# A vision tower on one core: the opening chain of small operations rearranged between ScalarE, VectorE and TensorE

### What is the reference?

```python
h = tok(blocks, x)                       # mean squared distance of 1024 patches (64 pixels) to 512 blocks
h = h + attn(layernorm(h), w_qkv, w_proj, b_proj)      # linear attention, 16 heads of 32
h = h + ffn(layernorm(h), sign(up_weight), sign(down_weight), ...)   # relu, hidden width 2048

def tok(blocks, uf):                     # uf: the image cut into 8x8 patches
    sq_a = sum(uf * uf); sq_b = sum(blocks * blocks)
    return (sq_a - 2.0 * uf @ blocks.T + sq_b) / 64
```

### What was edited?

ScalarE no longer scales the block rows; VectorE does so while ScalarE squares them. The squared norms are reduced into one column instead of two. The mean is taken over 65 columns instead of 128, and subtracted in two instructions (one narrow for the copied column, one over all four tiles) instead of four. GpSimd sets the constant tile first, and zeroes `bc` instead of `ba`. There are five dummy products instead of seven. One memset of `u2` and the second half of the pixel split move behind the low half of the pixel product, the first half of the split ahead of it.

```diff
-WARM = 7
+WARM = 5
 # GpSimd
+            nc.gpsimd.memset(mean_w[:], 1.0 / C).then_inc(meanw_set, 1)
+            pool.wait_ge(meanw_set, 1)
             nc.gpsimd.memset(shift[:, 0:1], -HALF / K8).then_inc(shift_set, 1)
 ...
-            nc.gpsimd.memset(mean_w[:], 1.0 / C).then_inc(meanw_set, 1)
-            pool.wait_ge(meanw_set, 1)
-            nc.gpsimd.memset(ba[:], 0.0).then_inc(ba_zero, 1)
-            pool.wait_ge(ba_zero, 1)
+            nc.gpsimd.memset(bc[:], 0.0).then_inc(bc_zero, 1)
+            pool.wait_ge(bc_zero, 1)
 # ScalarE
-            act.wait_ge(ba_zero, 1)
-            nc.scalar.activation(ba[:, :, 0:PIX], blk[:], ACT.Copy, bias=2.0 * HALF / PIX,
-                                 scale=-2.0 / PIX).then_inc(ba_done, 1)
 # VectorE
+            dve.wait_ge(ld_blk, 16)
+            nc.vector.tensor_scalar(ba[:, :, 0:PIX], blk[:], -2.0 / PIX, 2.0 * HALF / PIX, ALU.mult, ALU.add).then_inc(ba_done, 1)
             dve.wait_ge(sqb_done, 1)
-            dve.wait_ge(ba_zero, 1)
-            for col in (BIAS, ONE):
-                nc.vector.reduce_sum(ba[:, :, col], sq_junk[:, 0:CT, :], mybir.AxisListType.X).then_inc(ba_sq, 1)
+            nc.vector.reduce_sum(ba[:, :, BIAS], sq_junk[:, 0:CT, :], mybir.AxisListType.X).then_inc(ba_sq, 1)
             dve.wait_ge(ld_bt, 16)
             nc.vector.tensor_scalar(bt[0:PIX, :], bt_raw[0:PIX, :], -HALF, None, ALU.add).then_inc(bt_mid, 1)
-            nc.vector.memset(u2[ONE:ONE + 1, :].bitcast(f32), 1.0).then_inc(u2_set, 1)
 
             dve.wait_ge(mean_done, 1)
-            for t in range(CT):
-                nc.vector.tensor_tensor(bc[:, t, :], ba[:, t, :], ps[:, 7, 0:P], ALU.subtract).then_inc(bc_done, 1)
-
-            dve.wait_ge(hp_hi, 1)
-            dve.wait_ge(hb_zero, 1)
-            nc.vector.tensor_tensor(hb[0:ONE + 1, :], ps[0:ONE + 1, 3, :], ha[0:ONE + 1, :].bitcast(f32),
-                                    ALU.subtract).then_inc(hp_lo, 1)
-            dve.wait_ge(ld_uf, 16)
-            for half in range(2):
+            dve.wait_ge(ba_done, 1)
+            dve.wait_ge(ba_sq, 1)
+            dve.wait_ge(bc_zero, 1)
+            mean = ps[:, 7, 0:BIAS + 1].unsqueeze(1).to_broadcast([P, CT, BIAS + 1])
+            nc.vector.tensor_tensor(bc[:, :, ONE:ONE + 1], ba[:, :, BIAS:BIAS + 1], mean[:, :, BIAS:BIAS + 1],
+                                    ALU.subtract).then_inc(bc_done, 1)
+            nc.vector.tensor_tensor(bc[:, :, 0:BIAS + 1], ba[:, :, 0:BIAS + 1], mean, ALU.subtract).then_inc(bc_done, 1)
+
+            def split_pixels(half):
+
+                dve.wait_ge(ld_uf, 16)
                 toks = slice(half * CH, (half + 1) * CH)
 ...
+            split_pixels(0)
+            dve.wait_ge(hp_hi, 1)
+            dve.wait_ge(hb_zero, 1)
+            nc.vector.tensor_tensor(hb[0:ONE + 1, :], ps[0:ONE + 1, 3, :], ha[0:ONE + 1, :].bitcast(f32),
+                                    ALU.subtract).then_inc(hp_lo, 1)
+            nc.vector.memset(u2[ONE:ONE + 1, :].bitcast(f32), 1.0).then_inc(u2_set, 1)
+            split_pixels(1)
 # TensorE
-            pe.wait_ge(ba_sq, 2)
+            pe.wait_ge(ba_sq, 1)
             for t in range(CT):
-                last = mm(ps[:, 7, 0:P], mean_w[:], ba[:, t, :], start=(t == 0), stop=(t == CT - 1))
+                last = mm(ps[:, 7, 0:BIAS + 1], mean_w[:], ba[:, t, 0:BIAS + 1], start=(t == 0), stop=(t == CT - 1))
 ...
-                    if i == 0:
-                        pe.wait_ge(bc_done, t + 1)
+                    if i == 0 and t == 0:
+                        pe.wait_ge(bc_done, 2)
```

More of the change, by code:

```diff
@@ L114, in vit_tower @@
         st_out = sem("st_out")
-        ba_zero, shift_set, meanw_set, pick_0, pick_1, pick_set, ident_0, ident_set = (
-            sem("ba_zero"), sem("shift_set"), sem("meanw_set"), sem("pick_0"), sem("pick_1"), sem("pick_set"),
+        bc_zero, shift_set, meanw_set, pick_0, pick_1, pick_set, ident_0, ident_set = (
+            sem("bc_zero"), sem("shift_set"), sem("meanw_set"), sem("pick_0"), sem("pick_1"), sem("pick_set"),
             sem("ident_0"), sem("ident_set"))
```

### What does the profiler show before the change?

How to read it: one execution, slowest core, us unless ns; L and a number is a source line. 1 busy time by engine, 2 the same in 40 slices (tenths; PEclk the granted TensorE clock), 3 DMA queues, 4 the chain that set the end, 5 groups by cost and what they waited for, 6 DMA issues and landing times.

```text
span 194.6 us, 2579 instructions
## 1 busy us (share of the span) xinstructions
PE 185.8 (95%) x856; PEld 147.2 (76%) x856; DVE 125.0 (64%) x230; ACT 111.4 (57%) x197; POOL 76.4 (39%) x94
## 2 busy tenths in 40 slices
PE   7999997999999999789999999999999999999991
PEld 7666576798898887557787878787878788888780
DVE  5797999857575578994536363655653457774474
ACT  5386772454374477767837374746555569476500
POOL 7488093001950788756606060606053000740000
PEclk9999999999999999999999999999999999999999
DMA  5995094075010000699000000000000000220023
GB/s 126 368 387 198 0 291 145 0 218 214 3 48 6 0 5 0 217 294 336 18 3 0 0 2 3 0 0 0 0 0 3 0 0 0 108 86 22 0 80 139
DMA packets 11068, 16.16 MB, mean 83 GB/s; under 512 B 1328, under 2 KB 5424, under 8 KB 11056
## 3 DMA queue, kind: packets, MB, share of 16 engines
q1 hardware_dynamic: 10976, 15.74, 23.6%
q10 hardware_dynamic: 80, 0.26, 0.5%
HBM read 13.90 MB, written 2.10 MB: 82 GB/s over the span
## 4 chain that ended last, share of the span: by engine, by line
PE 79%; DVE 13%; ACT 4%; POOL 1%; issue 1%; ACTq 0%; POOLq 0%
PE ps L956 25%; PE ps L966 25%; PE ps L1041 10%; PE ps L1020 4%; PE ps L1033 3%; PE ps L1104 3%; DVE xa L759 2%; PE ps L931 2%; PE ps L910 2%; PE ps L999 1%; DVE z_lo L839 1%; ACT h_sb L517 1%; DVE st L733 1%; DVE k_lo L790 1%; POOL z_raw L447 1%
## 5 line engine op out<-in xcount | busy, mean ns | idle before, releaser
L966 PE MATMUL ps<-dn_sgn,hid_hi 128*128 128x512 f32 x64 | 25.0, 391 | 0.8 <-DVE hid_lo L865 0.8
L966 PE MATMUL ps<-dn_sgn,hid_lo 128*128 128x512 f32 x64 | 24.9, 390 | 0.0
L874 DVE SCALAR_TENSOR_TENSOR b_lo<-up_raw,b_hi 128x512 fp32r<-128x512 f32 x16 | 13.0, 813 | 10.3 <-ACT b_hi L535 10.2
L856 DVE SCALAR_TENSOR_TENSOR hid<-ps,us,s 128x512 f32<-128x512 f32 x8 | 6.0, 752 | 16.8 <-PE ps L956 16.8
L465 POOL TENSOR_TENSOR s_even<-sgb_even 128x256 fp32r<-128x256 f32 x4 | 3.0, 742 | 30.9 <-ACT sgb_even L612 30.7
L966 PEld LDWEIGHTS ps<-dn_sgn,hid_hi 128*128 128x128 f32 x64 | 12.0, 188 | 3.8 <-issue 1.2
L966 PEld LDWEIGHTS ps<-dn_sgn,hid_lo 128*128 128x128 f32 x64 | 12.0, 188 | 2.5
L478 POOL TENSOR_TENSOR h_sb<-scaled,h_sb 128x512 f32<-128x512 f32 x4 | 5.9, 1482 | 20.3 <-DVE scaled L774 20.3
L956 PE MATMUL ps<-z_hi,s_even 128*128 128x512 f32 x32 | 13.0, 406 | 0.8 <-DVE z_lo L839 0.8
L956 PE MATMUL ps<-z_hi,s_odd 128*128 128x512 f32 x32 | 13.0, 407 | 0.0
L1041 PE MATMUL ps<-wp_hi,at_hi 128*128 128x512 f32 x32 | 13.0, 407 | 0.0
(11 more groups left out here) (206 smaller groups left out, 540.4 us busy)
## 6 DMA issues: line engine op xcount, KB each, us to landing
up_raw<-w_up SPq DMA_DIRECT2D x8, 512.0 KB, 7.1
w_sb<-w_qkv SPq DMA_DIRECT2D x6, 512.0 KB, 7.4
dn_raw<-w_down SPq DMA_DIRECT2D x2, 1024.0 KB, 10.8
out<-h_sb SPq DMA_DIRECT2D x8, 256.0 KB, 2.0
dn_raw<-w_down SPq DMA_DIRECT2D x1, 1536.0 KB, 7.8
wp_raw<-w_proj SPq DMA_DIRECT2D x1, 1024.0 KB, 11.2
dn_raw<-w_down SPq DMA_DIRECT2D x1, 512.0 KB, 3.2
uf_raw<-uf_t ACTq DMA_DIRECT2D x1, 256.0 KB, 4.5
```

What stands on the lines that cost most here:

```text
L856: nc.vector.scalar_tensor_tensor(hid[:, 1, :], ps[:, c_bank, :], us[:, 2 * i + 1:2 * i + 2], s2[:], op0=ALU.mult, op1=ALU.add).then_inc(c2 ...
L874: nc.vector.scalar_tensor_tensor(lo, kept(i), 0.0, hi.bitcast(f32), op0=ALU.max, op1=ALU.subtract).then_inc(es_low, 1)
L966: last = mm(ps[:, banks[n], :], half[:, n * P:(n + 1) * P], signs, start=(start and part == 0), stop=(done is not None and part == 1))
```

### How long did it take before?

| | |
|---|---|
| time, median of 3 runs | 196.45 us (195.94 to 196.75) |
| time of the profiled execution | 196.39 us |
| its span in the trace | 194.6 us |
| busy share of the span: TensorE (PE) | 95% |
| VectorE (DVE) / ScalarE (ACT) / GpSimd (POOL) | 64% / 57% / 39% |
| share of the chain that ended last: L910, L931 | 1.7%, 2% |

### Faster or slower?

New time over old: 1.0126, so slower.

The changed kernel takes 198.89 us (198.36 to 199.45), against 196.5 us before: a ratio of 1.0126, 95% interval 1.0083 to 1.0169. It is slower by about 2.4 us; the two profiled executions differ by 2.0 us in span (194.6 and 196.6).

The account below looks back on a forecast made before the run. TensorE, never free before the first weight product, was taken as the bounding chain; its products shift by about 0.5 us and most reaches the end: 196.45 - 0.4 = 196.0. Predicted 196.1 us, range 195.3 to 198.2.

Parts of the forecast that it names:

- no change: Whole kernel: time within 0.5% of the kernel before, chance 0.62, against 0.13 faster and 0.25 slower.
- The step that failed: After the mean: pixel product, weight product and the copies after it shift by about 0.5 us, meant as earlier.
- The rival that was named: TensorE idles 0.8 us after the dummies; eight weight passes at 0.71 cost 2.2 us: 198.2 us; slower had chance 0.25.
- The dummies end: TensorE at the start: ten dummy passes of 0.24 us, begun about 0.3 earlier, end near 3.4 us.
- the mean begins: TensorE after the dummies: the mean waits for VectorE, ready near 4.2 us against 4.67, a gain of 0.3 to 0.4.
- The two subtractions: After the mean: four subtractions of 0.88 us together become two of about 0.5, ending before the pixel product does.
- The scaling: VectorE ahead of the mean: scaling the block rows takes about 0.3 us, perhaps delayed by a GpSimd memset ending at 3.51.
- A term that came to almost nothing: The mean on TensorE, 1.80 us: 65 columns instead of 128 shorten it by 0.1 to 0.3 us, limited by weight loads.

### Why was the prediction wrong?

The prediction gave 196.1 us with a range of 195.3 to 198.2 and most weight on "no change"; the kernel took 198.89 us, 1.26% more (interval 0.83 to 1.69%).

**The main cause.** Two small parts of the change, neither of them the rearranged arithmetic, account for the loss as far as these runs can tell. First, setting the constant tile first makes ScalarE issue the patch load 0.3 us earlier, ahead of the transposed blocks, which then land at 6.02 instead of 4.70 us; by the two traces this starts the pixel product 0.90 us later. Second, there are five dummy products instead of seven; in the trace of the changed kernel TensorE's passes stay at the slow level until 10 us instead of some 7, which makes the pixel and the weight product 0.62 + 0.48 = 1.1 us longer. With the first part alone in the kernel before the ratio was 1.0056, with the second alone 1.0055; with both taken back in the changed kernel it was 1.0017 (0.9990 to 1.0045), against 1.0126 (1.0083 to 1.0169) for the whole change. Taking back only the load gave 1.0105 (1.0047 to 1.0162), only the dummies 1.0077 (1.0043 to 1.0111) by six of ten runs and 1.0114 by all ten: either alone gives back little that can be told from the spread.

**What is shown of the dummies, and what isn't.** That dropping dummies costs time is shown by times alone (the 1.0055 above). The obvious mechanism, that the gap behind them keeps TensorE slow, isn't shown by the traces. With seven dummies the fast level came at about 4 us (gaps ahead of the pixel product filled), between 4 and 6 us (kernel before, constant tile first), between 7 and 8 us (kernel before), near 10 us (changed kernel, load and dummies both put back) and near 14 us (changed kernel, dummies alone put back); with five it came near 10 us in all three traces. In the execution with load and dummies both put back TensorE had worked without a break since 1.00 us. So these traces don't show how the dummies act, and what sets the moment of the rise in one execution stays open.

**The step that failed.** "Pixel product, weight product and the copies after it shift by about 0.5 us": this took the input of the pixel product as given at its old time, so the later landing of the transposed blocks was put at nothing. They came 1.3 us later, and VectorE's work on them was held to 7.27 us by a GpSimd operation that had begun 0.09 us earlier on the patches. The pixel product began at 7.37 instead of 6.47, 0.90 us later and not 0.5 earlier. The prediction had seen that the dummies start 0.3 us earlier when the constant tile is set first, but not that a load of another engine waits for the same tile.

**The rival that was named.** It said that the idle time behind the dummies would delay the faster clock and make eight weight passes 0.28 us longer each, 2.2 us in all, for 198.2 us. The clock was late, as it said: in the profiled pair that cost 1.1 us of the 2.0, half of the rival's price; the other 0.9 is the late start. A slow weight pass took 0.86 us, and not the 0.71 that the prediction read from the pixel product, but only the first of the eight was slow throughout, and the second in part. That idle time was the reason isn't shown, as said above; for it speaks that the changed kernel with seven dummies and three more products in the gap took 197.03 us, with its load still early. So the rival's time was near partly by luck: one of the two delays that made it up wasn't in it.

**What held.** The dummies end at 3.5 us and the mean begins at 4.26 (forecast: 3.4 and 4.2). The two subtractions took 0.14 + 0.41 us (forecast 0.5). The scaling took 0.52 us where 0.3, or more behind a GpSimd memset, was forecast; that memset ran until 3.52, and the scaling ended at 3.67.

**A term that came to almost nothing.** 65 columns were to shorten the mean by 0.1 to 0.3 us. It took 1.94 us for eight passes where they had taken 2.01. The eight weight loads take 1.78 us in either kernel, for they are the same 128 x 128 tiles; that they set the length of the mean is the likely reason, which no run tested.

**Open.** How much of each single part's 0.55% is the load and how much the clock can't be told apart by execution. In the one profiled execution of the kernel before with five dummies, the load was late too, with the old order of issue; in the kernel before with the constant tile first, part of the loss is a wait of 0.35 us behind a memset that the changed kernel has moved. Times of one and the same kernel spread by one to nearly four microseconds here, and only one execution of each has a trace.

### What carries over to other kernels?

Before a setup instruction is moved forward, list all that waits for it, on every engine: a load that it releases earlier may take the place of one that is needed first. Dummy products are not free to drop just because they end after their input is ready; price the passes behind them at both clock levels. Don't read the clock's rise from one trace: with the same seven dummies it came anywhere from 4 to 14 us here. And where two loads land together, see which engines start on them, since the one on the chain may come second.

### What did the runs show of the hardware that was not expected?

- A load of 256 KB issued 0.24 us ahead of one of 128 KB on another queue, instead of 0.07 us behind it, delayed the smaller one from 4.70 to 6.02 us, and itself landed no earlier (5.96 us before, 5.95 after, by the start of the GpSimd operation that waits for it). In all four traces with the larger load issued first, work on the smaller one began at 5.71 to 6.24 us; with it issued behind, at 4.70, 4.90 and 5.04 us, but in one trace, 0.08 us apart, at 6.04. The Trainium skill, "DMA: Bandwidth & Descriptors", section "Issuing engines are not separate DMA queues", says that loads of all issuing engines interleave on the same 16 DMA engines; the 21 packets of the patch load moved by 3 us, against one in the kernel before, agree.
- One VectorE operation of 64 x 512 elements took 0.42 us with GpSimd idle and 0.62 to 1.28 us with GpSimd at work when it began; in all seven traces of the second kind it ended 0.27 or 0.28 us after GpSimd's operation.
- TensorE that had reached the fast level kept it over an idle time of 1.34 us (kernel before with the constant tile first: behind it the two pixel passes took 1.10 us together, against 2.04 in the changed kernel).
- In one execution of the changed kernel with the load and the dummies put back, TensorE worked without a break from 1.00 us and reached the fast level only near 10 us; in another kernel with the same seven dummies it did at about 4 us.
